# Projections stage: the load of each next image split into two transfers of 128 channels

### What does this kernel compute?

```python
x = x + _L0_conv_ref(_gn(x), L0_conv_w, L0_conv_b)      # mixing inside shifted 8 x 8 windows
x = x + _L1_conv_ref(_gn(x), w_qkv, w_dw, w_pw, w_proj, ...)
# in _L1_conv_ref:
qkv = einsum('bchw,oc->bohw', x, w_qkv)                 # the projections, 256 -> 768 channels
y = depthwise 5x5 (qkv), then grouped 1x1 (w_pw)
q, k, v of concatenate([qkv, y]);  vk = v k^T;  out = vk q / (vk q)[-1]
out = einsum('bchw,oc->bohw', out, w_proj), then batch norm
```

### What does the change do?

The load of an image, one transfer of 256 channels, becomes two of 128 channels. The first is issued where the whole load was. The second is issued by ScalarE in chunk n = 1 of the next image, behind the first copy of that chunk. The two semaphores `x_loaded` now stand for the halves and no longer for the two buffers, and VectorE waits at the first and at the third quarter of the moments.

```diff
+            def load_half(b, par, half):
+                act.dma_start(x1[par][:, half, :], x1_dram[b, P * half:P * half + P, :]).then_inc(x_loaded[half], 16)
+
...
                         key(0)
+                        if n == 1 and not (isinstance(b, int) and b == 0) and not (last_body and par == 1):
+                            load_half(b - 1, 1 - par, 1)
...
                         for g in range(GROUPS):
                             act.wait_ge(K["x_stored"][par][g], 16 * PIECES[g] * (B // 2))
-                        act.dma_start(x1[par][:, :, :], x1_dram[b, :, :].rearrange("(t p) n -> p t n", p=P))\
-                            .then_inc(x_loaded[par], 16)
+                        load_half(b, par, 0)
...
             def moments(b, par, i, quarter):
 
-                if quarter == 0:
-                    at_least(dve, x_loaded[par], 16 * i)
+                if quarter % 2 == 0:
+                    at_least(dve, x_loaded[quarter // 2], 16 * (b - 1))
```

### What did one profiled run look like?

The page is one execution under the profiler, slowest core; times in us unless marked ns, Lnnn a source line. Parts: engine busy times, 40 slices in busy tenths (PEclk is TensorE's granted clock), DMA queues, the critical chain, the costliest instruction groups (busy, mean ns, idle before and its releaser), DMA issues. The chain is left out here.

```text
span 2481.9 us, 66780 instructions
## 1 busy us (share of the span) xinstructions
PE 2359.1 (95%) x25485; PEld 1881.4 (76%) x25485; DVE 1993.8 (80%) x2653; ACT 1494.8 (60%) x1864; POOL 1098.1 (44%) x1476
## 2 busy tenths in 40 slices
PE   5999799999999999799999999999999889999998
PEld 5889687787787788577888888888888656666666
DVE  7887688788788787788888888888888688888775
ACT  5777576665566566566677667667776434443342
POOL 6722387787787787300000000000000078888887
PEclk9999899999999999899999999999999999999999
DMA  7874688988888889988888888888888777777774
GB/s 287 334 300 172 218 297 314 325 294 318 305 289 311 325 284 323 264 207 203 206 213 208 207 208 210 209 209 207 210 206 210 218 259 276 273 282 270 271 271 135
DMA packets 300877, 628.38 MB, mean 253 GB/s; under 512 B 50688, under 2 KB 252160, under 8 KB 291456
## 3 DMA queue, kind: packets, MB, share of 16 engines
q1 hardware_dynamic: 295072, 590.38, 77.4%
q10 hardware_dynamic: 4592, 31.63, 3.5%
q0 software_dynamic: 1008, 3.67, 0.4%
HBM read 327.81 MB, written 300.94 MB: 253 GB/s over the span
## 5 line engine op out<-in xcount | busy, mean ns | idle before, releaser
L1558 PE MATMUL c_ps<-dh,wh 128*128 128x512 f32 x1152 | 463.5, 402 | 15.3 <-DVE wl L1708 9.8
L1473 ACT ACTIVATE dh<-image 128x1632 fp32r<-128x1632 f32 x192 | 301.4, 1570 | 267.7 <-PE c_ps L1558 252.3
L1558 PE MATMUL c_ps<-dh,wl 128*128 128x512 f32 x1152 | 455.2, 395 | 0.0
L1558 PE MATMUL c_ps<-dl,wh 128*128 128x512 f32 x1152 | 453.5, 394 | 1.6 <-issue 1.6
L1917 POOL TENSOR_TENSOR ql<-image,qh 128x1024 fp32r<-128x1024 f32 x1 | 2.4, 2356 | 964.4 <-DVE ql L2148 964.4
L1666 DVE TENSOR_TENSOR dl<-image,dh 128x1632 fp32r<-128x1632 f32 x192 | 356.3, 1856 | 74.0 <-ACT dh L1473 74.0
L1128 PE MATMUL o_ps<-xh,wqh 128*128 128x512 f32 x768 | 320.0, 417 | 10.8 <-issue 6.7
L1905 POOL TENSOR_TENSOR ql<-image,qh 128x1024 fp32r<-128x1024 f32 x126 | 301.4, 2422 | 9.0 <-ACT qh L1936 9.0
L1128 PE MATMUL o_ps<-xl,wqh 128*128 128x512 f32 x768 | 303.8, 396 | 0.0
L1128 PE MATMUL o_ps<-xh,wql 128*128 128x512 f32 x768 | 302.5, 394 | 0.0
L1558 PEld LDWEIGHTS c_ps<-dh,wh 128*128 128x128 f32 x1152 | 217.5, 189 | 68.2 <-DVE wl L1708 9.9
(11 more groups left out here) (212 smaller groups left out, 5164.4 us busy)
## 6 DMA issues: line engine op xcount, KB each, us to landing
qkv_scratch<-stage SPq DMA_DIRECT2D x384, 408.0 KB, 4.1
image<-qkv_scratch SPq DMA_DIRECT2D x189, 816.0 KB, 6.3
yq_scratch<-qy SPq DMA_DIRECT2D x64, 512.0 KB, 6.7
image<-qr_scratch SPq DMA_DIRECT2D x128, 256.0 KB, 6.2
image<-yq_scratch SPq DMA_DIRECT2D x128, 256.0 KB, 5.4
ox<-x_scratch SPq DMA_DIRECT2D x8, 4096.0 KB, 15.4
qr_scratch<-qs SPq DMA_DIRECT2D x126, 256.0 KB, 3.0
out<-ox SPq DMA_DIRECT2D x7, 4096.0 KB, 12.7
```

Of the source, the lines that this page charges most:

```text
L1473: act.activation(dh[kind][:, :], raw[kind], ACT.Copy).then_inc(hi_ready, 1)
L1558: last = pe.matmul(c_ps[:, m, :], w[hp][:, kind, part, o:o + P], cells[:, :, HALF * dy:HALF * dy + HALF * NB], start=(k == 0), stop=(k == 5))
```

### How fast was the old version?

| | |
|---|---|
| time, median of 3 runs | 2485.61 us (2483.74 to 2488.34) |
| the profiled execution's own time | 2483.67 us |
| span of its profile | 2481.9 us |
| granted TensorE clock, mean | 0.988 |
| PE busy | 2359.1 us (95%) |
| DVE busy | 1993.8 us (80%) |
| ACT busy | 1494.8 us (60%) |
| POOL busy | 1098.1 us (44%) |
| first and last load of x1 in the projections | 363.5 and 830.0 us |

### What did the forecast say?

The prediction took TensorE to bound the projections; 7 us of stalls and about 1 us of clock made 8 us less, giving 2477.8 us, between 2471.5 and 2484.5 us.

### Faster or slower?

About level: a run takes 0.48% less time than it did.

| | before | after |
|---|---|---|
| time, median of 6 runs each | 2486.09 us | 2475.47 us |
| range | 2483.74 to 2488.40 us | 2471.91 to 2476.12 us |
| the profiled execution's own time | 2483.67 us | 2475.53 us |
| span of its profile | 2481.9 us | 2473.8 us |
| granted TensorE clock, mean | 0.988 | 0.987 |

The ratio of after to before is 0.9952, with a 95% interval of 0.994 to 0.9963: 10.6 us less.

The account below looks back on a forecast made before the run.

Parts of the forecast that it names:

- TensorE bounds the stage: In the projections TensorE is the bound: 89.7 of 93.0 us in the first image under a load.
- the last chunk's stores meet half of the backlog: At the image's end, stores of the previous image's last chunk should land before VectorE needs the buffer; backlog peak roughly halved.
- 1.2 us of stall from each of six images: In the projections most TensorE stalls go, about 1.2 us in each of six images, 7 us.
- about 1 us for the clock: In some images of the projections the clock that fell after the stalls gives back about 1 us.
- 12.5 us for the most that the loads can cost: Six images at 93.1 us against the seventh's 91.0: 2.1 us each, 12.5 us in all, at most.
- let the second half land in 8 us: Second half's consumer, the third quarter of the moments, comes about 23 us later against 8 us to land; no new wait.
- the stall at the jump of the loop: In the 94.7 us image a TensorE stall not put down to a store; left out of the gain.
- Its way to the other side: Second half lands on undrained stores, wait moves to third and fourth chunk: 1 us more per image, 2491.6 us; slower 0.07.
- two chunks of buffering: What the second half's load delays, some 13 us later, has two chunks of buffering again.
- its sum: For the whole kernel, 7 us from stalls and about 1 us from the clock make 8 us less.

### Why the prediction held, and where its terms were off

The main cause of the 10.6 us: a store of a `stage` tile that is issued right behind a load of x1 has some 12 us until VectorE wants the buffer again (12.2 us in the first image before). Behind a load of 4 MB it took 15.1 us, behind one of 2 MB 9.2 us. In each of the five images with a stall VectorE's wait ended 0.1 us after such a store had landed; the late stores held VectorE up to 4.0 us, and TensorE, the engine that bounds the projections, up to 2.9 us. With the load halved and its second half some 13 us later, TensorE has no such stall left. The profiles of seven kernels agree with it: in the four where the tiles took 14.0 to 15.1 us with 12.2 to 12.6 us of room TensorE stalled for 8.7 to 11.0 us in all, and the time was that of before, within 0.1%; in the three where they took less than their room (9.2 of 11.3 us, 4.3 of 12.3 us, 11.3 of 19.2 us) it had no such stall.

- The prediction said that TensorE bounds the stage and that the load is paid through the stores, GpSimd and VectorE. Shown: with the loads left out the time fell to 2471.7 us from 2487.5 us, and TensorE's stalls for VectorE's copy of kv, the keys and values, were gone.
- It said that splitting helps because the last chunk's stores meet half of the backlog. Shown: with both halves issued together at the end of the image the kernel took 2487.3 us against 2487.5 us, and the waits of TensorE came back with 11.0 us. A whole load issued some 8 us earlier, in chunk 7, gave 2487.7 us against 2485.8 us: moving the 4 MB there isn't enough, the stall moves along.
- It took 1.2 us of stall from each of six images, 7 us. The trace had 10.3 us, in five images. This is the term that was mis-sized: no row stood behind 1.2 us, and the one stall that had been read was of 2.9 us. The image with the jump of the loop had no stall for a store, before or after.
- It took about 1 us for the clock. TensorE's clock fell to 0.93 behind a stall and the mean of the first image was 0.98; after it is 1.00. In the first and the fifth image, whose mean clock rose from 0.98 to 1.00, PE's busy time fell by 1.0 and 1.6 us, with the same matmuls. Over the six images it fell by 3.3 us (535.8 to 532.6) and PE's idle time by 9.6 us (22.0 to 12.4); the two make up the 12.8 us. So this term too was set low. That the clock follows the stall was read from the traces; no run held it apart.
- It held 12.5 us for the most that the loads can cost, with the seventh image's 91.0 us as one free of load. That image isn't free: the tables for the next stage are loaded in it, with DMA at 0.96. Without loads the six images take 542.7 us where they took 557.8 us, so the cost was 15.1 us, and 12.8 of them came back.
- It let the second half land in 8 us. A half took 10.6 us, while the stores moved 2.11 MB beside it where they had moved 0.51 MB. Its consumer comes two chunks later, and no wait appeared.
- It left the stall at the jump of the loop as it was: 4.36 us before, 4.54 after, and 4.11 us with no load at all.
- Its way to the other side, a wait that moves to the third and fourth chunk behind the second half and comes twice, hardly came: VectorE waited up to 0.6 us for a store in the third chunk of three of the six images, and PE was busy 11.99 of the 12 us from 387.7 us. But it was close: a store behind the second half took 12.7 us in the first image, with 12.2 us of room. The prediction's "two chunks of buffering" are no more than that.
- Its forecast follows from its sum but for a slip: 8 us less than 2485.6 us is 2477.6 us and not 2477.8.

The six images gained 12.8 us, the profiled execution as a whole 8.1 us, the medians 10.6 us. The stages behind the projections took 1470.6 us before and 1475.4 us after in the two traces. They took 1471.0 us with the load in shorter rows, 1473.4 us with both halves together and 1474.5 us with the whole load in chunk 7, so times this far apart come without the change too; six executions of each kernel are what the 10.6 us rest on.

How the engines share their time explains the numbers beside the load. While both queues held work they moved one packet each: 95 and 95 in 4 us. A row of the load is 16 KB and a packet of the stores about 1 KB, so that the stores got 6.8% of the engines. The Trainium skill says on its page "DMA: Bandwidth & Descriptors", section "Queues, rings and completion order", that each engine goes round the queues that have work, a packet at a time. The 95 and 95 packets of the trace agree with it. It doesn't follow that shorter rows help: with rows of 4 KB the count was 341 to 331 packets and the stores got 22.9%, yet the tiles landed after 14.3 us and the time was 0.9991 of before (0.9981 to 1.0).

What stays open: the whole load in chunk 1 of the image went without a stall. The stores right behind it landed after 11.3 us and had 19.2 us of room; the next pair landed 0.4 to 1.8 us before its buffer was wanted. But that kernel takes its moments later and its time was 0.6% above before, so no run shows whether that place would do in the kernel as it is. Nor was a smaller first part tried, against the last 2.3 us.

### What carries over to other kernels?

A large prefetch on another queue is not free because its own consumer comes late: compare how long the small stores behind it take to land with the time until their buffer is written again, and cut the prefetch into parts with some time between them until the first is below the second. That time differs from place to place (12.2 us at the end of an image, 19.2 us in chunk 1), so read it where the prefetch is issued. Parts issued back to back, the whole prefetch some 8 us earlier, and shorter rows left the time within 0.1% of where it was. A baseline "without the load" has to be a stretch without any other load.

### What did the runs show of the hardware that was not expected?

- While both queues were busy the DMA engines shared themselves out by packets and not by bytes: 95 to 95 packets with rows of 16 KB, 341 to 331 with rows of 4 KB, each in 4 us.
- TensorE stood still at the jump of the loop for 4.1 to 4.7 us in seven kernels, with a load issued there or none at all, and for 8.06 us in the one whose load of 4 MB had been issued 9 us ahead of it. The records name no releaser. But in all eight profiles TensorE goes on 2.8 to 3.2 us after a packet of 16 KB starts on queue q8, whose kind is "instruction"; that packet starts 1.2 to 1.6 us into the idle time in the seven, and 5.0 us into it in the one. So the long stand goes with a late packet of that queue; that the queued load delayed it is a guess.
- Taking the moments a chunk later, with two quarters in chunk 4 (VectorE is 80% busy), moved the ratio to before from 0.9952 to 1.0073. The six images took 30.0 us more, 575.0 against 544.9 us. TensorE waited 2.6 us for the moments in each, 15.5 us in all, and its busy time for the same matmuls rose by 15.6 us, at a mean clock of 0.93 to 0.98 in these images where it was 1.00 in all but one (0.96).
